# Attention stage: a new order of norms, root transposes, squares and sines

**Trace summary.** The page is one execution under the profiler, slowest core; times in us unless marked ns, Lnnn a source line. Parts: engine busy times, 40 slices in busy tenths (PEclk is TensorE's granted clock), DMA queues, the critical chain, the costliest instruction groups (busy, mean ns, idle before and its releaser), DMA issues.

```text
span 925.9 us, 14084 instructions
## 1 busy us (share of the span) xinstructions
PE 744.1 (80%) x4128; PEld 409.7 (44%) x4129; DVE 620.9 (67%) x1009; ACT 347.8 (38%) x600; POOL 234.6 (25%) x222
## 2 busy tenths in 40 slices
PE   8437799899962996997899799999817999999920
PEld 5224455555631443443444344445405666666610
DVE  6877655556633559799787987886883555555545
ACT  5724333334312435453644454433432333333300
POOL 4016534444420100101210111111112444444310
PEclk9859999999995998899799999999958999999975
DMA  9936567765434600600441110265593333333259
GB/s 327 402 111 225 215 220 272 279 229 159 131 109 159 134 26 15 142 25 0 95 65 23 49 20 12 57 209 144 216 385 120 115 114 113 113 113 113 91 214 365
DMA packets 45306, 137.26 MB, mean 148 GB/s; under 512 B 5840, under 2 KB 5840, under 8 KB 41936
## 3 DMA queue, kind: packets, MB, share of 16 engines
q1 hardware_dynamic: 27888, 86.38, 25.8%
q0 software_dynamic: 17376, 50.34, 19.7%
HBM read 85.32 MB, written 51.38 MB: 148 GB/s over the span
## 4 chain that ended last, share of the span: by engine, by line
PE 64%; DVE 18%; issue 6%; DMA 5%; ACT 4%; SPq 1%; POOL 1%; DVEq 0%; POOLq 0%; ACTq 0%
PE bank L612 53%; PE bank L606 4%; PE bank L686 3%; DMA space<-y_rows 2%; DVE space L1453 2%; DVE space L1456 2%; PE bank L798 2%; DVE bst L1237 1%; PE bank L732 1%; DVE space L1246 1%; SPq L475 1%; DMA space<-xn_rows,slot_src 1%; DVE space L1303 1%; DMA y_rows<-space,slot_dst 1%; DMA space<-x_in 1%
## 5 line engine op out<-in xcount | busy, mean ns | idle before, releaser
L612 PE MATMUL bank<-space 128*128 (+3 forms) x2958 | 581.2, 349 | 56.1 <-DVE space L1307 25.6
L612 PEld LDWEIGHTS bank<-space 128*128 128x128 f16 (+1 forms) x2958 | 272.0, 99 | 317.9 <-issue 59.0
L539 POOL DMA_INDIRECT y_rows<-space,slot_dst x78 | 99.4, 1275 | 163.1 <-DVE space L1367 163.1
L1348 DVE TENSOR_TENSOR space<-bank,space 128x512 f16<-128x512 f32 x78 | 53.9, 692 | 88.1 <-issue 47.3
L535 POOL DMA_INDIRECT space<-xn_rows,slot_src x78 | 76.2, 977 | 132.5 <-PE bank L606 70.4
L971 ACT ACTIVATE space<-space 128x352 f32<-128x352 f32 x78 | 38.7, 496 | 186.3 <-DVE space L1354 186.3
L1354 DVE SCALAR_TENSOR_TENSOR space<-bank,space 128x352 f32<-128x352 f32 x78 | 40.9, 524 | 68.4 <-PE bank L612 62.2
L606 PE MATMUL bank<-ident,space 128*128 128x128 f32 x440 | 66.9, 283 | 15.9 <-issue 13.8
L1367 DVE TENSOR_SCALAR space<-bank,slot_gate 128x512 f32<-128x512 f32 x78 | 58.6, 751 | 20.0 <-PE bank L612 17.4
L1453 DVE SCALAR_TENSOR_TENSOR space<-space,cang 128x512 f32<-128x512 f32 x84 | 63.0, 750 | 5.5 <-ACT space L1045 3.3
L606 PEld LDWEIGHTS bank<-ident,space 128*128 128x128 f32 x440 | 54.7, 146 | 24.5 <-issue 17.5
(11 more groups left out here) (172 smaller groups left out, 719.6 us busy)
## 6 DMA issues: line engine op xcount, KB each, us to landing
space<-ffn_w SPq DMA_DIRECT2D x8, 1472.0 KB, 10.7
w_saved<-space SPq DMA_DIRECT2D x8, 1472.0 KB
space<-w_saved SPq DMA_DIRECT2D x8, 1472.0 KB, 9.2
space<-y_rows SPq DMA_DIRECT2D x40, 256.0 KB, 6.0
xn_rows<-space SPq DMA_DIRECT2D x8, 1024.0 KB, 11.4
space<-x_in SPq DMA_DIRECT2D x7, 1024.0 KB, 5.7
space<-att_w SPq DMA_DIRECT2D x12, 518.0 KB, 4.1
space<-y_rows POOLq DMA_DIRECT2D x6, 1024.0 KB, 9.2
```

Source lines behind the costliest of these rows:

```text
L539: gp.indirect_dma_start(y_rows, bass.IndirectOffsetOnAxis(ap=slot_dst[:, t:t + 1], axis=0), yo[:, t % 2], None).then_inc(y_st[t % 2], 16)
L612: last = pe.matmul(dst, a, b, start=(n == 0), stop=(n == len(terms) - 1))
L1348: v.tensor_tensor(xl[:, par], bank[par][:, :], xh[:, par], ALU.subtract).then_inc(m_xl, 1)
```

**Timings so far.**

- median of three runs: 929.33 us (927.79 to 929.58)
- the profiled execution, its own time: 927.66 us
- its span: 925.9 us
- mean granted TensorE clock: 0.919
- TensorE busy: 744.1 us (80%)
- VectorE busy: 620.9 us (67%)
- ScalarE busy: 347.8 us (38%)
- GpSimd busy: 234.6 us (25%)
- chain that ended last, by engine: PE 64%, DVE 18%, issue 6%, DMA 5%, ACT 4%

**Task.**

```python
x = x + 0.5 * ffn(layernorm(x))
x = x + attn(layernorm(x))        # the stage that the change touches
x = x + 0.5 * ffn(layernorm(x))
# attn, T = 2048 rows, 512 wide, 6 heads of 128:
q, k, v = (causal_conv4(h @ W) for W in (Wq, Wk, Wv))
theta, psi = q[..., ::2] * inv_freq, k[..., ::2] * inv_freq
phi = theta - shifted(theta)
alpha, beta = sigmoid(h @ Wa), sigmoid(h @ Wb)
state = rotate(state, phi) * alpha + beta * rotate(v, psi)
out = rotate(state, -theta)
o = out * rsqrt(mean(out ** 2) + eps) * rms_w * silu(h @ Wg)
return o @ Wo
```

**Modification.** On TensorE the next chunk's first three transposes go ahead of the output projection and the spreading of the sigmoids, and in the other units the root transposes stand behind one more projection. On ScalarE the first two norms of the next chunk go to the end of the chunk's first unit, the squares go ahead of one or more other operations, and in the second unit the sines go ahead of the sigmoids. On VectorE the statistics of the next chunk go ahead of the convolution of the first unit, and their offset behind it. In the third unit of all but the first chunk the sines go ahead of an evacuation and the repeated roots.

```diff
--- before.py
+++ after.py
@@ -821,19 +821,19 @@
                     project(u + 1, 4)
                     project(u + 1, 5)
                     if p == 1 and c < NCH - 1:
+                        transpose_tile(c + 1, 0)
+                        transpose_tile(c + 1, 1)
+                        transpose_tile(c + 1, 2)
                         if c:
                             project_out(c - 1, 0)
-                        transpose_tile(c + 1, 0)
-                        transpose_tile(c + 1, 1)
-                        spread(u + 1)
-                        transpose_tile(c + 1, 2)
                         leave_low(c + 1, 0)
                         leave_low(c + 1, 1)
+                        spread(u + 1)
+                        transpose_tile(c + 1, 3)
                         if c:
                             project_out(c - 1, 1)
-                        transpose_tile(c + 1, 3)
+                        leave_low(c + 1, 2)
                         mean_square(u)
-                        leave_low(c + 1, 2)
                         leave_low(c + 1, 3)
                         logits(c + 1)
                         project(u + 2, 0)
@@ -864,8 +864,8 @@
                         if p == 2 and c:
                             project_out(c - 1, 2)
                         project(u + 2, 2)
+                        project(u + 2, 3)
                         spread_roots(u)
-                        project(u + 2, 3)
                         if p == 2 and c:
                             project_out(c - 1, 3)
 
@@ -1116,45 +1116,45 @@
                 for u in range(UNITS - 1):
                     c, p = divmod(u, PAIRS)
                     evacuate(u + 1, 4)
+                    if p != 1:
+                        squares(u)
                     evacuate(u + 1, 5)
-                    if u == UNITS - 2:
-                        copy_pair(1, 0)
-                    squares(u)
                     if p == 1 and c < NCH - 1:
-                        normalise(c + 1, 0)
-                        normalise(c + 1, 1)
-                        if c:
-                            out_tile(c - 1, 0)
                         x_high(c + 1, 0)
                         normalise(c + 1, 2)
                         x_high(c + 1, 1)
-                        gate_high(u - 1)
                         normalise(c + 1, 3)
+                        x_high(c + 1, 2)
+                        squares(u)
+                        if c:
+                            out_tile(c - 1, 0)
                         x_low(c + 1, 0)
                         x_low(c + 1, 1)
-                        x_high(c + 1, 2)
+                        x_high(c + 1, 3)
+                        gate_high(u - 1)
+                        x_low(c + 1, 2)
+                        mean_squares(u)
+                        x_low(c + 1, 3)
                         if c:
                             out_tile(c - 1, 1)
-                        x_high(c + 1, 3)
-                        mean_squares(u)
-                        x_low(c + 1, 2)
-                        x_low(c + 1, 3)
+                        trig(u + 1)
                         sigmoids(c + 1)
-                        trig(u + 1)
                         evacuate(u + 2, 0)
                         repeat_roots(u)
                         evacuate(u + 2, 1)
                         evacuate(u + 2, 2)
                         evacuate(u + 2, 3)
                     elif p == 1:
+                        copy_pair(1, 0)
+                        squares(u)
                         copy_pair(1, 1)
                         copy_raws(1, 0)
                         gate_high(u - 1)
                         out_tile(c - 1, 0)
                         copy_raws(1, 1)
+                        trig(u + 1)
                         out_tile(c - 1, 1)
                         mean_squares(u)
-                        trig(u + 1)
                         repeat_roots(u)
                         out_tile(c - 1, 2)
                         out_tile(c - 1, 3)
@@ -1166,12 +1166,19 @@
                         mean_squares(u)
                         if p == 2 and c:
                             out_tile(c - 1, 2)
-                        evacuate(u + 2, 2)
-                        repeat_roots(u)
-                        trig(u + 1)
+                            trig(u + 1)
+                            evacuate(u + 2, 2)
+                            repeat_roots(u)
+                        else:
+                            evacuate(u + 2, 2)
+                            repeat_roots(u)
+                            trig(u + 1)
                         evacuate(u + 2, 3)
                         if p == 2 and c:
                             out_tile(c - 1, 3)
+                        if p == 0 and c < NCH - 1:
+                            normalise(c + 1, 0)
+                            normalise(c + 1, 1)
 
             def attention_end():
                 u = UNITS - 1
@@ -1531,8 +1538,6 @@
                 for u in range(UNITS):
                     c, p = divmod(u, PAIRS)
                     recur(u)
-                    if p == 1 and c < NCH - 1:
-                        offset(NCH + c + 1, 0, c_rstd)
                     if p == 2 and c < NCH - 1:
                         sigmoids_low(c + 1)
                     if u == UNITS - 1:
@@ -1542,13 +1547,15 @@
                     if u:
                         normalise_gate(u - 1)
                     add_squares(u)
+                    if p == 0 and c < NCH - 1:
+                        v.wait_ge(cy_in[1], 16 * (c + 1))
+                        variance(xgrp)
                     if u == 0:
                         convolve(u + 1)
                     else:
                         convolve(u + 1, lambda: gate_low(u - 1))
                     if p == 0 and c < NCH - 1:
-                        v.wait_ge(cy_in[1], 16 * (c + 1))
-                        variance(xgrp)
+                        offset(NCH + c + 1, 0, c_rstd)
 
             def attention_end():
```

**Estimate beforehand.** The prediction took waits, not speed, to bound TensorE and VectorE around the change. Boundary 15 us plus root transposes 5 us minus 2 us given back made 18 us, so 929.3 to 911.3 us, range 903 to 922 us.

**Outcome.** New time over old: 0.9727, so faster.

| | before | after |
|---|---|---|
| median | 929.32 us (927.79 to 929.58, four runs) | 902.56 us (900.46 to 903.98, four runs) |
| the profiled execution, its own time | 927.66 us | 903.98 us |
| its span | 925.9 us | 901.5 us |
| mean granted TensorE clock | 0.919 | 0.918 |
| TensorE busy | 744.1 us (80%) | 738.4 us (82%) |

The ratio is 0.9727 (95% interval 0.9705 to 0.9749): faster by 2.7%, a gain of 25.4 us (to 904.0 us); the median lies 26.8 us lower, 0.4 us under the predicted range, where 18 us had been forecast.

The account below looks back on a forecast made before the run.

Parts of the forecast that it names:

- What bounds the stage: Around the change, TensorE and VectorE run short through waits: 15.7 us on TensorE, 34.3 us on VectorE over 317 to 560 us.
- Boundary, 15 us: Chunk boundaries: earlier statistics and norms let transposes start about when projections end; 5 to 6 us for two, 4 for third.
- The remaining wait for the norms: Two later chunks: norms still need the offset behind the convolution, so some 2 us of wait stays.
- the sines let VectorE follow: Second units: sines ahead of the sigmoids let VectorE follow TensorE's earlier start; no size of its own.
- Root transposes, 5 us: TensorE's 8.9 us of root waits: a 2.6 us projection in front covers most, short second-unit ones stay; 5 us gained.
- nothing is won in the first units: First units: VectorE is full, 17.46 of 18 us in one stretch, so no gain there.
- Squares, no term: ScalarE's squares moved ahead of evacuations in first and third units: the forecast sum gave this no gain or loss.
- Give back of 2 us in the first units through the later statistics: First units: the statistics delay the sines by 3.3 us, costing 2 us.
- The way to the other side, 932 us: Norms waiting for the offset hold up ScalarE's evacuations, late sines each first recurrence; with lost clock 932 us; slower 0.04.

**Why the prediction was right in direction and too small.**

The change took the kernel from 929.32 to 902.56 us (ratio 0.9727, interval 0.9705 to 0.9749), which is 25.4 us by the ratio. The main cause is the new order at the boundary of the chunks: the next chunk's statistics and first norms come a unit earlier, and its transposes go ahead of the output projection. With this block alone put back the kernel took 916.68 us, 13.3 us worse than the changed kernel by the ratios, and the kernel before with this block alone took 916.3 us, 12.6 us better. Which part of the block carries it was not tried apart. The other half is the later root transposes (9.5 us lost when put back, interval some 5 to 14) and the earlier squares (7.7 us lost). The earlier sines cost about 2 us when put back in all units but the eleventh, within the measurement's uncertainty. The four losses sum to 32.3 us, more than the gain of the whole. Part of that is seen as waits that replace each other: with the root transposes put back TensorE waited 12.5 us for the roots, and 2.7 us less for the norms.

- **What bounds the stage.** The prediction said that TensorE and VectorE both have slack at the same place, in waits. Right. TensorE's waits fell from 33.3 to 13.9 us between the first and the twelfth recurrence, VectorE's for the squares and the sines from 42.0 to 11.3 us, and the busy time of VectorE did not change. The stage became 28.0 us shorter: 19.4 us are TensorE's waits, and 8.3 us are fewer busy microseconds of TensorE (269.1 to 260.8), part of them through the clock of the second units and part because work slid out of the measured stretch (1281 to 1269 matmul records).
- **Boundary, 15 us.** The block was to let the transposes start about when the projections end. The size was nearly right: 12.6 to 13.3 us. The remaining wait for the norms was put at some 2 us at each of the two later boundaries; TensorE's was 4.14 us at the middle one (4.63 us on the load queue) and 1.0 us at the last. That the sines let VectorE follow was right as a description: the three second units went from 82.4 to 68.0 us. But with the boundary put back and the sines still early the second units also lasted only 68.7 us, and the third units paid, 88.2 us instead of 77.3. The unit that shows the time is not the one with its cause.
- **Root transposes, 5 us.** They were to come behind one more projection, and the term was mis-sized: put back, they cost 8 to 9.5 us. It began from 8.9 us of waits in a stretch that ended at 560 us, whereas the stage ran on to 625 us and had 12.5 us of them, seven of 1.8 us. It expected short waits to stay in the second units, but in the kernel after no wait at a root transpose is left in the stage. And it was added to the view that nothing is won in the first units, where VectorE is full: with the root transposes put back the first units lasted 110.9 us instead of 106.9 and the third 78.4 instead of 77.3.
- **Squares, no term.** This is the step that failed outright: the sum had nothing for them, though the diff moved them ahead of the second gate's evacuation in first and third units, and VectorE's waits for the squares were the largest row that the prediction read (17.6 us). With the squares alone put back behind the evacuation the kernel took 910.09 us, 7.7 us worse. The chain is TensorE's projection of the first gate, its evacuation, the squares, VectorE's addition, the convolution, the sines and the next recurrence, and an evacuation too many ahead of the squares puts them 2.6 us later (the two evacuations started one projection of TensorE apart, at 463.62 and 466.21 us).
- **Give back of 2 us in the first units through the later statistics.** It did not occur. The statistics stood between the convolution and the second unit's recurrence before, and stand ahead of the convolution now, so VectorE's order is as long as it was: the middle first unit took 25.87 us before and 25.86 us after. The sines, now late, ended at 423.75 us there and held up no recurrence, which started behind the convolution at 426.00 us. The first units together went from 109.9 to 106.9 us.
- **The way to the other side, 932 us.** The norms were to wait for the late offset and hold up ScalarE's evacuations. ScalarE did wait for the offset, but only 2.4 us in all, 1.3 us at most.

The sum of 18 us was so short mainly by the squares (7.7 us), by the rest of the root transposes (3 to 4.5 us) and by the 2 us given back, less some 2 us that the boundary was put too high. These corrections add up to 29 to 30 us where 25.4 us were measured, as the parts overlap.

The clock took part in the boundary's gain. In the kernel before, 6.95 us of idle load queue ended at 442.40 us. The granted clock had fallen to the lower of its two levels (0.50, 1.2 GHz) just before, between 440 and 441 us, and stayed there for the first 8 us of work (stretch, length, busy us of PE, PEld, DVE, ACT and POOL, then clock, DMA share and GB/s):

```profile
442.00:444.00 2.00, 1.59 (x8) 1.57 (x8) 1.90 (x4) 1.98 (x4) 0.16 (x1) 0.50 0.00 0
444.00:446.00 2.00, 2.00 (x8) 0.86 (x7) 1.93 (x4) 2.00 (x4) 0.74 (x1) 0.50 0.45 38
446.00:448.00 2.00, 2.00 (x7) 0.81 (x6) 1.90 (x4) 2.00 (x5) 0.00 (x0) 0.50 0.62 101
448.00:450.00 2.00, 2.00 (x6) 0.62 (x5) 1.97 (x3) 0.45 (x1) 0.00 (x0) 0.50 0.72 186
```

In the kernel after the mean clock of 424 to 426 us was 0.83, while TensorE still stood idle, then 0.50, and back near full in the stretch from 432 us:

```profile
426.00:428.00 2.00, 1.04 (x4) 0.72 (x4) 1.97 (x3) 1.90 (x3) 0.00 (x0) 0.50 0.00 0
428.00:430.00 2.00, 1.35 (x6) 0.90 (x6) 1.97 (x3) 2.00 (x5) 0.00 (x0) 0.50 0.00 0
430.00:432.00 2.00, 2.00 (x7) 1.11 (x8) 2.00 (x3) 1.55 (x3) 0.00 (x0) 0.50 0.00 0
432.00:434.00 2.00, 2.00 (x10) 0.93 (x9) 1.97 (x4) 0.65 (x1) 0.00 (x0) 0.97 0.57 206
```

The Trainium skill, in "TensorE: Matmul & The Clock Gate", section "What's actually happening", says that the throttled clock is the default and that activity releases it; the trace agrees, with 0.50 behind the idle time and 1.00 once TensorE had worked for some time. How much of the 13 us is clock and how much is wait was not separated by a run. The mean clocks allow an estimate. The three second units had 0.75, 0.82 and 0.94 in 26.78, 28.90 and 26.70 us before, which is 13.5 us short of full clock. With the new boundary alone they had 0.77, 0.86 and 1.00 in 22.67, 24.65 and 22.66 us, 8.7 us short. So the clock's share of the 12.6 us is an estimated 5 us or less.

**What to carry to other kernels.**

Read for every unit which engine is full, and then follow one pass through all engines: an engine that is full in a unit does not protect the unit from a late handing on elsewhere. A third unit with TensorE busy for 26.34 of 26.34 us became 28.86 us long, again with TensorE busy throughout, when one evacuation was put ahead of the squares; the window merely held 140 matmul records instead of 129, work that had slipped from its neighbour. Give every operation that the diff moves its own term, beginning with the largest waits, and take the waits over the whole stage. Two parts that act on different waits add up: the new boundary alone gained 12.6 us and all the rest without it 12.1 us, beside 25.4 us together. Parts on the same path replace each other: with root transposes and squares alone moved, 12.5 us of waits for the roots went and the wait for the norms rose from 15.7 to 19.1 us.

The Trainium skill, in "Perfetto Trace Analysis", section "Identifying the Most-Contended Engine", takes the engine with the highest occupancy as the most contended one, to be optimized first, and judges TensorE's headroom by its work against the peak rate and by the busy share of its weight loads. Here TensorE had the highest busy share (80%, its weight loads 44%), and the gain did come out of its waits, but in good part through orders on ScalarE and VectorE that feed it: ScalarE, busy 38% of the span, issued the late norms and the late squares.

**What the runs showed of the hardware that was not expected.**

The transposes by TensorE (four of 128 by 128 in f32) took 1.11 us at the granted clock of 0.50 and 0.60 us at 1.00, so by this trace they follow the clock as the matmuls do. The eighteen matmuls of an output projection took 5.94 us across the slow stretch of the kernel before and 4.05 us at full clock in the kernel after.

A shorter stand kept the clock: where TensorE stood 4.14 us at the middle boundary the second unit's mean clock was 0.86, and with the root transposes put back it stood 0.91 us there and the clock was 1.00.
